# Moving the out-projections and the narrow group's last value products to other steps of an attention pipeline

**Profiler page.** One profiled execution on the slowest core, in us unless ns is written; L12 is line 12 of the kernel. 1 busy time (PEld: TensorE's weight loads), 2 busy tenths in 40 slices (PEclk: granted clock), 3 DMA queues, 4 the chain that ended last, 5 costly groups with the idle time before them and its releaser, 6 DMA issues. The chain is left out here.

```text
span 1453.1 us, 39320 instructions
## 1 busy us (share of the span) xinstructions
PE 1408.4 (97%) x14538; PEld 969.9 (67%) x14538; DVE 1125.5 (77%) x3001; ACT 1080.8 (74%) x2623; POOL 636.6 (44%) x924
## 2 busy tenths in 40 slices
PE   8999999999999999999999999898999999999997
PEld 7666766766766766766766766576667667667665
DVE  6777887877877877877877878567778778778784
ACT  5877777777777777777777777567777777777774
POOL 2444444444444544544544544443444444444442
PEclk9999999999999999999999999999999999999998
DMA  2000000000000000000000000100000000000001
GB/s 55 21 2 7 7 2 7 7 2 7 8 2 7 7 2 7 8 2 7 7 2 7 5 2 2 28 0 5 2 7 7 2 7 7 2 7 4 2 2 30
DMA packets 19581, 11.05 MB, mean 8 GB/s; under 512 B 7864, under 2 KB 19136, under 8 KB 19392
## 3 DMA queue, kind: packets, MB, share of 16 engines
q1 hardware_dynamic: 19392, 8.53, 2.2%
HBM read 7.48 MB, written 1.05 MB: 6 GB/s over the span
## 5 line engine op out<-in xcount | busy, mean ns | idle before, releaser
L407 POOL TENSOR_SCALAR a_prob<-a_prob,a_recip 128x128 f32<-128x128 f32 (+7 forms) x768 | 564.4, 747 | 716.9 <-DVE a_recip L686 716.9
L588 ACT ACTIVATE a_prob<-a_prob,a_neg_max 128x128 f32<-128x128 f32 (+7 forms) x768 | 595.1, 775 | 141.9 <-DVE a_neg_max L666 135.6
L666 DVE CUSTOM_DVE_ANT_0 a_prob<-scores,att_rel 128x128 f32<-128x128 f32 (+7 forms) x768 | 549.8, 753 | 121.1 <-PE scores L484 120.8
L528 PE MATMUL O<-a_PT,att_V 128*64 128x512 f32 (+3 forms) x2304 | 433.8, 498 | 0.0
L511 PEld LDWEIGHTS TP<-ident,a_prob 64*128 64x128 f32 x4040 | 245.8, 138 | 135.9 <-issue 127.8
L511 PE MATMUL TP<-ident,a_prob 64*128 64x64 f32 x4040 | 305.1, 229 | 1.0 <-POOL a_prob L407 0.7
L484 PE MATMUL scores<-a_Kh,a_Qh 64*128 64x512 f32 (+3 forms) x1152 | 287.3, 393 | 4.6 <-DVE a_Ql L654 2.8
L484 PE MATMUL scores<-a_Kl,a_Qh 64*128 64x512 f32 (+3 forms) x1152 | 256.8, 345 | 0.0
L597 ACT ACTIVATE a_PT<-TP 128x128 f32<-128x128 f32 (+3 forms) x382 | 186.7, 489 | 88.7 <-PE TP L511 49.0
L484 PE MATMUL scores<-a_Kh,a_Ql 64*128 64x512 f32 (+3 forms) x1152 | 251.9, 344 | 0.0
L528 PEld LDWEIGHTS O<-a_PT,att_V 128*64 128x64 f32 x2304 | 140.3, 136 | 161.2 <-issue 114.4
(11 more groups left out here) (125 smaller groups left out, 1597.2 us busy)
## 6 DMA issues: line engine op xcount, KB each, us to landing
x<-L_attn_inputs SPq DMA_DIRECT2D x4, 256.0 KB, 4.9
att_raw<-L_attn_W_qkv SPq DMA_DIRECT2D x16, 64.0 KB, 2.0
att_raw<-L_attn_W_qkv SPq DMA_DIRECT2D x32, 32.0 KB, 2.0
att_w_o<-L_attn_W_out SPq DMA_DIRECT2D x16, 64.0 KB, 1.8
out<-x SPq DMA_DIRECT2D x1, 1024.0 KB, 5.1
a_wv<-L_attn_W_qkv SPq DMA_DIRECT2D x1, 512.0 KB, 6.2
a_wv<-L_attn_Wv SPq DMA_DIRECT2D x1, 512.0 KB, 3.7
att_raw<-L_attn_Wq SPq DMA_DIRECT2D x8, 64.0 KB, 2.0
```

The costliest lines, as they stand in the source:

```text
L407: nc.gpsimd.tensor_scalar(p, p, self.recip[:, h, e % 4:e % 4 + 1], 0.0, ALU.mult, ALU.add)\
L528: mm = nc.tensor.matmul(core.O[h * D:(h + 1) * D, lo:512], self.V[:, b * QT + k, j * D:(j + 1) * D], self.PT[g][:, h, k, lo:512], start=(k ...
L588: nc.scalar.activation(p[:, 0:nk], p[:, 0:nk], ACT.Exp, bias=self.neg_max[:, h, e % 4:e % 4 + 1], scale=-1.0, accum_out=self.row_sum[:, h, ...
L666: nc.vector.tensor_tensor_reduce(out=self.prob[h][s % 4][:, 0:nk], in0=core.S[h][:, 0:nk], in1=self.rel[:, SEQ - nk:SEQ], scale=-slope / 8 ...
```

**Timings so far.**

| | before |
|---|---|
| time, median of 3 runs (lowest to highest) | 1454.29 us (1450.84 to 1455.58) |
| profiled execution: its time, span | 1454.91 us, 1453.1 us |
| busy: PE, DVE, ACT, POOL | 1408.4, 1125.5, 1080.8, 636.6 us |
| share of the span: PE, DVE, ACT, POOL | 97%, 77%, 74%, 44% |

**Task.**

```python
x = x + _L0_attn_ref(_layernorm(x), W_qkv, W_out)       # 32 query heads, 16 key heads, causal, ALiBi
x = x + _L0_ffn_ref(_layernorm(x), w_gate, w_up, w_down)
x = x + _L1_attn_ref(_layernorm(x), Wq, Wk, Wv, Wo, bo)  # 16 heads, causal
x = x + _L1_ffn_ref(_layernorm(x), gate_w, w1, b1, w2, b2)  # 8 experts; one over its capacity adds nothing

# one attention, head size 64
scores = einsum('bhqd,bhkd->bhqk', q, k) / sqrt(64) + bias;  masked where key > query
attn = softmax(scores);  out = einsum('bhqk,bhkd->bhqd', attn, v)
return out.reshape(B, S, heads * 64) @ W_out
```

**Change tried.** In the steps of one unit, with tile numbers of the unit whose scores are being made:

- The two out-projections of a unit now both stand in the step of tile 0, between the two projections there. Before, the wide group's stood in that step ahead of both projections and the narrow group's in the step of tile 2 of the next unit, ahead of both projections.
- The narrow group's last two value products go from the step of tile 1 to that of tile 2, behind the two projections.
- DVE has the two `add`s in the step of tile 0, one after the other, and none in that of tile 2.
- At the end of each attention, the sums and squares of the next layernorm are put in other steps.

```diff
     def values_due(self, s):
         e = s - LAG - 4
         q, part = e // 4, e % 4
-        if not 0 <= q < self.n // 4 or (q % 2 == 0 and part % 2):
+        if not 0 <= q < self.n // 4:
             return None, ()
-        return q, (range(0, 2), range(2, 3), range(3, 5), range(5, 8))[part] if q % 2 else (part, part + 1)
+        if q % 2:
+            return q, (range(0, 2), range(2, 3), range(3, 5), range(5, 8))[part]
+        return (None, ()) if part in (1, 2) else (q, (0, 1) if part == 0 else (2, 3))
 
     def outed(self, s):
-        for late in (7, 9):
-            q = (s - LAG - late) // 4
-            if 0 <= q < self.n // 4 and s == 4 * q + LAG + late and late == (9 if q % 2 else 7):
-                return q
-        return None
+        if s >= self.n:
+            return {0: (self.n // 4 - 4, self.n // 4 - 3), 3: (self.n // 4 - 2,), 8: (self.n // 4 - 1,)}\
+                .get(s - self.n, ())
+        u, late = divmod(s - LAG - 5, QT)
+        return (2 * u - 2, 2 * u - 1) if late == 0 and u >= 1 else ()
...
             if 1 in turns:
                 turn(e, 1)
-            if (q := self.outed(s)) is not None:
+            for pj in self.projected(s)[:1]:
+                project(*pj)
+            for q in self.outed(s):
                 out(q)
-            for pj in self.projected(s):
+            for pj in self.projected(s)[1:]:
                 project(*pj)
...
-            if (q := self.outed(s)) is not None:
+            for q in self.outed(s):
                 add(q)
...
     def norm_scalar(self, act, late):
-        if -4 <= late < 0:
-            norm.square(act, G, range(late + 4, late + 5))
+        if late == 1:
+            norm.square(act, G)
         if late == 2:
+            norm.root(act, G)
             norm.square(act, G + 1)
+            norm.root(act, G + 1)
         if late == 3:
-            norm.root(act, G)
-            norm.root(act, G + 1)
             norm.square(act, G + 2)
-        if late == 4:
             norm.root(act, G + 2)
+        if late == 6:
+            norm.round(act, G)
             if self.ffn is not None:
                 self.core.nc.scalar.activation(norm.first_use[:], self.core.ones_row[:, 0:1], ACT.Silu)
-        if late == 6:
-            norm.round(act, G)
...
     def norm_vector(self, dve, late):
-        if late == 0:
-            norm.variance(dve, G)
-        for g in {-5: (0,), 2: (1, 2)}.get(late, ()):
+        for g in {0: (0, 1), 3: (2,)}.get(late, ()):
             wait(dve, self.dve_moved, self.emptied[self.fill["out", self.n // 4 - 4 + g]][1])
             norm.stats(dve, G + g)
```

More of the change, by code:

```diff
@@ L720, in norm_vector @@
         norm, G = self.norm, self.group
-        if late == 0:
-            norm.variance(dve, G)
-        for g in {-5: (0,), 2: (1, 2)}.get(late, ()):
+        for g in {0: (0, 1), 3: (2,)}.get(late, ()):
             wait(dve, self.dve_moved, self.emptied[self.fill["out", self.n // 4 - 4 + g]][1])
             norm.stats(dve, G + g)
+        if late == 2:
+            norm.variance(dve, G)
+            norm.variance(dve, G + 1)
         if late == 3:
             norm.scale(dve, G)
-            norm.variance(dve, G + 1)
             norm.scale(dve, G + 1)
-        if late == 4:
             norm.variance(dve, G + 2)
```

**Estimate beforehand.** PE, busy for 97% of the span, was taken to bound the loop; -0.6 + 0.9 + 0.8 = +1.1 us a unit, times 48 units, +53 us, gave 1506 us, range 1468 to 1530 us.

**Effect.** The edit cost 4.3% of the run time.

| | before | after |
|---|---|---|
| time, median (lowest to highest) | 1454.88 us (1450.84 to 1455.58) | 1516.42 us (1516.16 to 1517.54) |
| profiled span | 1453.1 us | 1515.7 us |
| ratio, 95% interval | | 1.043 [1.041, 1.0451] |
| busy: PE, DVE, ACT, POOL | 1408.4, 1125.5, 1080.8, 636.6 us | 1433.5, 1127.4, 1074.7, 636.4 us |

The account below looks back on a forecast made before the run.

Parts of the forecast that it names:

- the removed wait: PE's out-projections ahead of the projections: no more waiting for ACT to empty a ring bank, saving 0.6 us a unit.
- The late reciprocal: DVE takes tile 7's reciprocal behind the later adds, POOL ends late, PE's second-head transposes wait about 0.9 us a unit.
- The second wait: Step of tile 2: PE's second projection waits for DVE's later copy of tile 7, 0.5 to 1.2 us.
- Neutral in sum: PE, steps of tiles 0 and 1: one more out-projection (about 0.87 us) against value products gone (0.87 us).
- The rival forecast: DVE and POOL have slack, both stalls vanish, only 0.6 us a unit is saved: 1425 us; chance of faster 0.13.

**Why the prediction was right in the outcome, and which of its steps failed.**

**The main cause.** The changed kernel takes 1516.42 us against 1454.88 us because both moves take PE's work out of a stretch that DVE's list does not let get shorter. The stretch runs from DVE's first copy of tile 6 to PE's second projection in the step of tile 2, which writes the bank that DVE's last copy of tile 7 reads. From the first of these copies until the last is behind it DVE works for 4.57 to 4.58 us without a gap, before and after, and where PE waits for that last copy the stretch takes 4.80 us. Before, PE filled it with value products (0.81 us from their start to the next work) and an out-projection (0.88 us). Now these are done outside it, and in the stretch PE stands still. From one profiled execution of each kernel, in us:

| kernel | time | a unit | the stretch | the rest of the unit |
|---|---|---|---|---|
| before | 1454.88 | 27.32 | 5.09 | 22.23 |
| before, first projection ahead of the out-projection | 1439.32 | 27.00 | 4.85 | 22.15 |
| changed, value products put back in the stretch | 1476.31 | 27.83 | 4.80 | 23.03 |
| changed | 1516.42 | 28.63 | 4.80 | 23.83 |
| changed, reciprocal of tile 7 ahead of the adds | 1511.29 | 28.64 | 4.80 | 23.84 |
| the same, one subtraction of DVE cut short in the stretch | 1489.39 | 28.12 | 4.28 | 23.84 |

The out-projection taken out of the stretch costs 0.83 us a unit, the value products another 0.80 us. The stretch gives back at most 0.05 us, since 4.80 us is where DVE's list ends. In times it is 37 and 40 us, 77 us together (the first with the reordered tails in it, which no run changed alone). The order of projection and out-projection saves 14 to 16 us against the kernel before, which leaves the measured 62 us. The early reciprocal changes neither part of the unit, and the subtraction cut short changes the stretch alone, by its whole 0.52 us.

**The direction and the size** were right: forecast were 1506 us and a range of 1468 to 1530 us, and 1.1 us a unit where the traces show 1.3 (48 times 1.1 us on 1454 us is 1507 us, not 1506, a slip that changes nothing). That the number came so near was in part luck: the prediction added up two waits of PE and took off a saving, and of these three terms one was twice too large and one was worth nothing in the unit, as follows.

**What the removed wait was worth** was mis-sized. The prediction gave 0.3 us for each out-projection, 0.6 us a unit, for a wait of 0.18 us and the exposed weight load. With only the order changed, the unit fell from 27.32 to 27.00 us: 0.32 us, half of it. The page of the kernel before had the size: 12.4 and 5.1 us of idle time ahead of all 96 out-projections, 0.18 us each. With the order changed they were 2.9 and 0.6 us, 14.0 us less, and the time fell by 14.0 us (1453.27 to 1439.32 us).

**The late reciprocal**, forecast to make PE wait 0.9 us a unit for POOL's multiplication of tile 7, is the step that failed. The wait itself came as foreseen: POOL starts tile 7 after 2.08 us of idle time, not 0.67 us, and PE waits for it, 30.1 us in 49 waits (0.61 us each). But as a term of the sum it is nothing. With the reciprocal taken before the adds the wait for POOL was gone, and the kernel took 1511.29 us, 5 us less; the unit stayed at 28.64 us, against 28.63 us, and what was saved lay in the last units of the two attentions and between the attentions. Behind that wait stood DVE's list, which held PE back just as long.

**The second wait** was foreseen too, at the right instruction, and sized at 0.5 to 1.2 us; the rows show 0.60 us (27.6 us in 46). The reason given was only half of it. The out-projection no longer in front was right. That DVE would be late because of the reciprocal and POOL was not: with POOL's wait gone, PE waited 31.2 us at this copy and another 12.8 us at a rest ahead of it. Nor do the two adds make it late: cut to one element each they gave 0.9 us (1510.39 against 1511.29 us), as DVE then waited 0.62 us for PE's transposes of tile 6. A subtraction inside the stretch, cut from 0.68 to 0.16 us, gave 21.9 us (1489.39 us), and the unit fell from 28.64 to 28.12 us: all of the 0.52 us came back. So DVE is late because the stretch opens only when PE has brought it the transposes of tile 6, and DVE's list in it is longer than what PE has left to do there.

**"Neutral in sum"** was true of PE's work and led past the larger part. The forecast took it that one out-projection more in the step of tile 0 and the value products gone from the step of tile 1 (0.87 us each) cancel. But the value products were moved from ahead of a wait to behind it, and that cost 0.80 us a unit, their whole length from start to start; the out-projection, moved from inside the stretch to ahead of it, cost 0.83 us.

**The rival forecast**, that DVE and POOL had more slack than one unit shows so that only the saving stayed, did not come about: the trace has the two waits 49 and 46 times, with 48 units, and DVE has no gap in the stretch.

**The busy share** of PE could not have told this: it rose by 25 us (1408.4 to 1433.5) with the same 14538 matmuls in a slower kernel, and was 1405.8 us in the fastest one. The Trainium skill, "Trainium Kernel Development and Optimization", in Performance Expectations, calls matmul busy time a bad metric for how close a kernel is to roofline, because matmuls are pipelined. The trace agrees: PE is 95% busy in the span after, with more idle time in each unit, which shows in the distances between starts. "Perfetto Trace Analysis", also of the Trainium skill, in Optimization Strategy, says that the most-contended engine can change over time and that interleaving such regimes may help. This case agrees, on the scale of one unit: PE is the busier engine over the whole of it, DVE has no gap for 4.58 us of it, and the kernel before did 1.69 us of PE's work in that stretch which the changed kernel does outside it.

**What to carry to other kernels.**

Before moving work on the bottleneck engine, find the stretches in which another engine works without a gap between two points that the first one meets, and compare the two lists there: work taken out of such a stretch is not saved there and is paid for where it lands. Two waits in one stretch are not two terms: here one of 30.1 us in total could be removed and the unit stayed as long. Take the first away in thought and ask which row ends last then. And of a change with several parts, time the parts alone: here exchanging the first projection with the out-projection gives 1%, and the two moves that came with it cost 5%.

**What the runs showed of the hardware.**

One size is of use: DVE's subtraction from PSUM took 0.68 us at 512 columns (0.60 us from its start to that of the next instruction) and 0.16 us at 16 columns (0.08 us to the next), so that 0.52 us went from the stretch by an instruction that was still issued.
